# Three products of rounded halves replaced by one plain fp32 product in a mixture-of-experts and scan layer

## What was changed

All matmul operands become plain fp32 (F32): one matmul for each product in place of three, for the gate, both layers, the projections, the shift by `be2` and the output product. All operations that made halves go. The DMAs load weights straight into the tensors that the products read, and ACT takes out their means in place. `h` has two buffers in place of one with its halves. The bias is a 128-row operand with 125 rows of zeros, where it was one of 3 rows; its memset is on POOL. `wgt` has three buffers, and the routing chain has 12 links for 17. The order of calls of all engines is new.

```diff
-        def exact_product(pe, out, lhs, rhs, first, last):
-
-            (lh, ll), (rh, rl) = lhs, rhs
-            pe.matmul(out, lh, rh, start=first, stop=False, skip_group_check=True)
-            pe.matmul(out, lh, rl, start=False, stop=False, skip_group_check=True)
-            return pe.matmul(out, ll, rh, start=False, stop=last, skip_group_check=True)
...
-                exact_product(pe, bank[:], part(xT[r % 2], slice(None), tok), part(w1, slice(None), k, at), k == 0, False)
+                pe.matmul(bank[:], xT[r % 2][:, tok], w1[:, k, at], start=k == 0, stop=False, skip_group_check=True)
...
-            pe.matmul(bank[:], ones3[:], bias3[:, 0, 2 * eh:2 * eh + 2, :].rearrange("r e f -> r (e f)"),
+            pe.matmul(bank[:], ones[:], bias[:, 0, 2 * eh:2 * eh + 2, :].rearrange("r e f -> r (e f)"),
...
-                    m = exact_product(pe, bank[:, (e % 2) * D:(e % 2 + 1) * D], part(hT, slice(None), e, tok),
-                                      part(w2, slice(None), h, slice(e * D, (e + 1) * D)), False,
-                                      e % 2 == 1 and h == KT - 1)
+                    m = pe.matmul(bank[:, (e % 2) * D:(e % 2 + 1) * D], hT[r % 2][:, e, tok], w2[:, h, e * D:(e + 1) * D],
+                                  start=False, stop=e % 2 == 1 and h == KT - 1, skip_group_check=True)
...
-        def x_low(dve, r):
-            dve.wait_ge(S["xhi"], r + 1)
-            dve.tensor_tensor(xT[r % 2][1], px(r)[:], xT[r % 2][0].bitcast(F32), ALU.subtract).then_inc(S["xlo"], 1)
...
-        def h_high(dve, r, e):
-
-            dve.wait_ge(S["relu"], r * 8 + 2 * e + 2)
-            dve.tensor_copy(hT[0][:, e, :], hT32[:, e, :]).then_inc(S["hhi"], 1)
-
-        def h_low(eng, r, e):
-            eng.wait_ge(S["hhi"], r * 4 + e + 1)
-            eng.tensor_tensor(hT[1][:, e, :], hT32[:, e, :], hT[0][:, e, :].bitcast(F32), ALU.subtract)\
-               .then_inc(low_done[r][e // 2], 1)
...
-                act.activation((w1, w2)[layer][0][at], w_raw[layer][at], ACT.Identity, bias=mean).then_inc(w_high[layer], 1)
+                act.activation(w, w, ACT.Identity, bias=mean).then_inc(w_ready[layer][eh], 1)
```

More of the change, by code:

```diff
@@ L26 @@
 BF16 = mybir.dt.bfloat16
-F32R = mybir.dt.float32r
 CORES = 8
@@ L78, in sem @@
             return ctx.enter_context(nc.semaphore(name))
-        def sbr(name, shape):
-            return sb(name + "_hi", shape, F32R), sb(name + "_lo", shape, F32R)
         banks = [ctx.enter_context(nc.psum_tensor(f"bank{i}", [P, BANK], F32)) for i in range(8)]
         x = sb("x", [P, BLOCKS * 2 * D])
[L90 to L93, removed]
+        w1 = sb("w1", [P, KT, E * D])
+        w2 = sb("w2", [P, KT, E * D])
+        gw = sb("gw", [P, KT, E])
         gb = sb("gb", [P, E])
         g2b = sb("g2b", [P, E * D])
-        be2r = sb("be2r", [3 * E, D], F32R)
+        be2s = sb("be2s", [E, D])
         names = ["ar", "ai", "k", "v", "g", "q", "o"]
-        wp = {n: sbr(f"w_{n}", [P, KT, D]) for n in names}
+        wp = {n: sb(f"w_{n}", [P, KT, D]) for n in names}
         rows = sb("rows", [18, P])
-        take_low = sb("take_low", [3 * E, 1])
         cols = sb("cols", [P, 18])
@@ L107, in macaron_kernel @@
         eps2 = sb("eps2", [P, 1])
-        ones3 = sb("ones3", [3, P], BF16)
+        ones = sb("ones", [P, P], BF16)
         zeros = sb("zeros", [P, PT], BF16)
-        bias3 = sb("bias3", [3, 2, E, D], BF16)
+        bias = sb("bias", [P, 2, E, D], BF16)
         keep = sb("keep", [P, 1])
@@ L113, in macaron_kernel @@
         wmeans = sb("wmeans", [P, 2, 2, KT * 2])
-        shared = [sb(f"shared{i}", [P, 2 * E * D]) for i in range(5)]
+        shared = [sb(f"shared{i}", [P, 2 * E * D]) for i in range(4)]
         st_x = sb("st_x", [P, 2, 6])
@@ L121, in macaron_kernel @@
         xf = sb("xf", [P, 2 * D])
-        xT_all = sbr("xT", [P, 2, KT * PT])
-        xT = [tuple(t[:, i] for t in xT_all) for i in range(2)]
+        xT = [sb(f"xT{i}", [P, KT * PT]) for i in range(2)]
         sc = sb("sc", [P, 2, E])
@@ L130, in macaron_kernel @@
         sexp = sb("sexp", [P, 2, E])
-        wnew = sb("wnew", [P, 2, E])
-        whi = sb("whi", [P, 2, E], F32R)
         sden = sb("sden", [P, 2])
         srec = sb("srec", [P, 2])
-        wgt = [sb(f"wgt{i}", [P, 2, E]) for i in range(2)]
-        wsplit = sb("wsplit", [P, 2, 3 * E])
-        wT = sb("wT", [3 * E, PT], F32R)
+        wgt = [sb(f"wgt{i}", [P, 2, E]) for i in range(3)]
+        wT = sb("wT", [E, PT])
         junk = sb("junk", [P, 8, D], BF16)
@@ L147, in macaron_kernel @@
         u = [shared[2 + i][:].rearrange("p (j f) -> p j f", j=2) for i in range(2)]
[L148 to L153, removed]
+        hT = [sb(f"hT{i}", [P, E, KT * PT]) for i in range(2)]
         st_t = sb("st_t", [P, 2, 6])
@@ L160, in macaron_kernel @@
         z = sb("z", [P, 2, D])
-        zT = [sbr(f"zT{i}", [P, KT, PT]) for i in range(2)]
-        yT = sbr("yT", [P, KT, PT])
+        zT = [sb(f"zT{i}", [P, KT, PT]) for i in range(2)]
         def two(name):
@@ L308, in gate_scores @@
             if r == BLOCKS:
-                pe.wait_ge(A["zlo"], BLOCKS)
+                pe.wait_ge(A["zT"], KT * BLOCKS)
             for j in range(2):
                 for k in range(KT):
[L312 to L317, removed]
+                    m = pe.matmul(PG[:, j * E:(j + 1) * E], xT[r % 2][:, k * PT + j * P:k * PT + (j + 1) * P], gw[:, k, :],
+                                  start=j == 0 and k == 0, stop=j == 1 and k == KT - 1, skip_group_check=True)
             m.then_inc(S["gate"], 1)
@@ L344, in weights_transpose @@
             for j in range(2):
-                m = pe.transpose(PG[0:3 * E, j * P:(j + 1) * P], wsplit[:, j, :], ident[:])
+                m = pe.transpose(PG[0:E, j * P:(j + 1) * P], wgt[r % 3][:, j, :], ident[:])
             m.then_inc(S["wtr"], 1)
@@ L355, in shift @@
             for j in range(2):
-                m = pe.matmul(PG[:, j * D:(j + 1) * D], wT[:, j * P:(j + 1) * P], be2r[:],
+                m = pe.matmul(PG[:, j * D:(j + 1) * D], wT[:, j * P:(j + 1) * P], be2s[:],
                               start=(j == 0), stop=(j == 1), skip_group_check=True)
@@ L389, in layer2 @@
             bank = ZB[n % 2]
-            pe.matmul(bank[:], ones3[:], bias3[:, 1, 2 * eh:2 * eh + 2, :].rearrange("r e f -> r (e f)"),
+            pe.matmul(bank[:], ones[:], bias[:, 1, 2 * eh:2 * eh + 2, :].rearrange("r e f -> r (e f)"),
                       start=True, stop=False, skip_group_check=True)
@@ L581, in norm01 @@
             run = 2 * r + j
-            if r < 2 and j == 0:
-                for eh in range(2):
-                    act.wait_ge(w_ready[r][eh], 2 * KT)
             act.wait_ge(S["sq"], run * E + E)
@@ L656, in project @@
         def project(pe, n, b):
+            pe.wait_ge(A["zT"], KT * (b + 1))
+            pe.wait_ge(aw_loaded[n], 16)
             for h in range(KT):
                 for k in range(KT):
-                    m = exact_product(pe, scan_bank(n, b)[:, h * PT:(h + 1) * PT],
-                                      part(wp[n], slice(None), k, slice(h * P, (h + 1) * P)),
-                                      part(zT[b % 2], slice(None), k), h == 0 and k == 0, h == KT - 1 and k == KT - 1)
+                    m = pe.matmul(scan_bank(n, b)[:, h * PT:(h + 1) * PT], wp[n][:, k, h * P:(h + 1) * P], zT[b % 2][:, k],
+                                  start=h == 0 and k == 0, stop=h == KT - 1 and k == KT - 1, skip_group_check=True)
             m.then_inc(A["p_" + n], 1)
         def project_ar(pe, b):
-            if b == 0:
-                pe.wait_ge(aw_ready, len(names))
-            pe.wait_ge(A["zlo"], b + 1)
             if b == 1:
@@ L722, in out_product @@
                 for k in range(KT):
-                    m = exact_product(pe, scan_bank("o", b)[:, j * D:(j + 1) * D],
-                                      part(yT, slice(None), k, slice(j * P, (j + 1) * P)),
-                                      part(wp["o"], slice(None), k),
-                                      j == 0 and k == 0, j == 1 and k == KT - 1)
+                    m = pe.matmul(scan_bank("o", b)[:, j * D:(j + 1) * D], kvc[b % 2][:, k * PT + j * P:k * PT + (j + 1) * P],
+                                  wp["o"][:, k], start=j == 0 and k == 0, stop=j == 1 and k == KT - 1,
+                                  skip_group_check=True)
             m.then_inc(A["wo"], 1)
@@ L745, in norm_t @@
                                   ALU.subtract, ALU.mult).then_inc(A["z"], 1)
-        def z_low(dve, b):
-            dve.wait_ge(A["zev"], KT * (b + 1))
-            hi, lo = zT[b % 2]
-            for k in range(KT):
-                m = dve.scalar_tensor_tensor(lo[:, k], scan_bank("z", b)[:, k * PT:(k + 1) * PT], cols[:, 16 + k:17 + k],
-                                             hi[:, k].bitcast(F32), ALU.mult, ALU.subtract)
-            m.then_inc(A["zlo"], 1)
         def left(dve, b):
@@ L852, in z_high @@
                 act.wait_ge(cols_ok, 1)
```

(231 more changed lines are left out.)

424 lines of the change are left out of this document (139 added, 285 removed).

## What the kernel has to compute

```python
def ffn(x, gate_W, gate_b, W1, b1, g1, be1, W2, b2, g2, be2):   # E = 4 experts, D = 256
    w = softmax(top_2(x @ gate_W + gate_b))
    for each expert e:
        h = relu(layernorm(x @ W1[e] + b1[e]) * g1[e] + be1[e])
        y[e] = layernorm(h @ W2[e] + b2[e]) * g2[e] + be2[e]
    return sum over the two chosen experts of w * y[e], plus x

def attn(x, gamma, wq, wk, wv, wa, wg, wo):                      # 1024 tokens of a sequence
    xn = rmsnorm(x) * gamma
    q, k, v, g, a = xn @ wq, xn @ wk, xn @ wv, xn @ wg, complex(xn @ wa)
    a = sigmoid(abs(a)) * exp(i * angle(a))
    y = scan of  y = a * y_before + k * v   along the tokens
    return (q * real(y) * silu(g)) @ wo

x = x + 0.5 * ffn(layernorm(x))
x = x + attn(layernorm(x))
x = x + 0.5 * ffn(layernorm(x))
```

## The kernel as it stood

| what | value |
|---|---|
| median of 3 runs | 229.76 us (229.66 to 230.06) |
| span of the profiled execution (slowest core, core 2) | 229.3 us |
| spans of the 8 cores | 223.3 to 229.3 us |
| PE busy | 183.0 us (80%), 1113 matmuls |
| DVE busy | 191.9 us (84%) |
| ACT busy | 152.0 us (66%) |
| POOL busy | 91.5 us (40%) |
| chain that ended last, by engine | DVE 34%, PE 20%, issue 4%, ACT 3% |

### Profiler output for the unedited kernel

One profiled execution on the slowest core, in us unless ns is written; L12 is line 12 of the kernel. 1 busy time (PEld: TensorE's weight loads), 2 busy tenths in 40 slices (PEclk: granted clock), 3 DMA queues, 4 the chain that ended last, 5 costly groups with the idle time before them and its releaser, 6 DMA issues.

```text
span 229.3 us, 3541 instructions; the slowest of 8 cores (223.3 to 229.3 us)
## 1 busy us (share of the span) xinstructions
PE 183.0 (80%) x1113; PEld 145.3 (63%) x1113; DVE 191.9 (84%) x424; ACT 152.0 (66%) x459; POOL 91.5 (40%) x104
## 2 busy tenths in 40 slices
PE   5269679899899899898999564691296999999790
PEld 3256357577767577786888454691285867668580
DVE  3288749798998999999999988999999776856985
ACT  3362568876986798697967759467560246788742
POOL 6600000136587518169849640452405310000991
PEclk9958775999999999999999999798578899999978
DMA  5589400000000000000000000000000000000002
GB/s 149 132 222 324 144 1 3 0 0 0 3 0 3 3 0 0 1 3 0 1 3 0 1 3 0 0 0 0 0 3 0 0 1 0 4 0 0 3 23 69
DMA packets 6650, 6.30 MB, mean 27 GB/s; under 512 B 1066, under 2 KB 6504, under 8 KB 6632
## 3 DMA queue, kind: packets, MB, share of 16 engines
q1 hardware_dynamic: 6520, 6.06, 9.2%
q10 hardware_dynamic: 16, 0.01, 0.0%
q0 software_dynamic: 96, 0.01, 0.0%
HBM read 5.54 MB, written 0.52 MB: 26 GB/s over the span
## 4 chain that ended last, share of the span: by engine, by line
DVE 34%; PE 20%; issue 4%; ACT 3%; DVEq 1%; ACTq 0%
PE bank L246 6%; DVE x L541 5%; PE bank L247 4%; PE bank L248 4%; DVE kvb L803 4%; DVE phi L781 3%; DVE kvc L803 3%; DVE shared L508 2%; PE bank L373 2%; DVE sqa L776 2%; DVE phi L788 2%; DVE hT_hi L487 2%; DVE hT_lo L491 1%; DVE sqa L786 1%; ACT junk L573 1%
## 5 line engine op out<-in xcount | busy, mean ns | idle before, releaser
L573 ACT ACTIVATE junk<-bank 128x256 bf16<-128x256 f32 x96 | 35.9, 383 | 21.1 <-PE bank L338 13.0
L246 PE MATMUL bank<-w_hi,hT_hi 128*128 128x256 f32 x96 | 30.0, 313 | 0.0
L247 PE MATMUL bank<-w_lo,hT_hi 128*128 128x256 f32 x96 | 27.3, 285 | 0.0
L248 PE MATMUL bank<-w_hi,hT_lo 128*128 128x256 f32 x96 | 27.3, 285 | 0.0
L246 PE MATMUL bank<-w_hi,xT_hi 128*128 128x512 f32 x48 | 22.8, 475 | 3.5 <-ACT shared L590 3.5
L266 PE MATMUL bank<-zeros 128*128 128x256 bf16 x160 | 22.9, 307 | 2.4 <-POOL zeros L1120 2.4
L602 ACT ACTIVATE shared<-bank,cols 128x256 f32<-128x256 f32 x48 | 23.8, 566 | 1.2 <-PE bank L373 1.1
L246 PEld LDWEIGHTS bank<-w_hi,hT_hi 128*128 128x128 f32 x96 | 18.5, 193 | 6.1 <-issue 6.1
L626 POOL TENSOR_TENSOR shared<-shared,alpha 128x256 f32<-128x256 f32 x7 | 5.6, 801 | 40.0 <-DVE alpha L531 36.2
L266 PEld LDWEIGHTS bank<-zeros 128*128 128x128 bf16 x160 | 17.0, 110 | 6.1 <-POOL zeros L1120 2.4
L247 PE MATMUL bank<-w_lo,xT_hi 128*128 128x512 f32 x48 | 20.0, 417 | 0.0
(11 more groups left out here) (223 smaller groups left out, 571.0 us busy)
## 6 DMA issues: line engine op xcount, KB each, us to landing
shared<-in_L_ffn_W SPq DMA_DIRECT2D x8, 256.0 KB, 4.9
x<-in_x SPq DMA_DIRECT2D x4, 256.0 KB, 7.0
g2b<-in_L_ffn_g SPq DMA_DIRECT2D x1, 512.0 KB, 7.0
out_x<-x SPq DMA_DIRECT2D x4, 128.0 KB, 1.7
sqa<-in_L_attn_wa SPq DMA_DIRECT2D x1, 256.0 KB, 6.2
sqb<-in_L_attn_wa SPq DMA_DIRECT2D x1, 256.0 KB, 6.5
mag<-in_L_attn_wk SPq DMA_DIRECT2D x1, 256.0 KB, 6.7
phi<-in_L_attn_wv SPq DMA_DIRECT2D x1, 256.0 KB, 6.5
```

The costliest lines, as they stand in the source:

```text
L246: pe.matmul(out, lh, rh, start=first, stop=False, skip_group_check=True)
L247: pe.matmul(out, lh, rl, start=False, stop=False, skip_group_check=True)
L248: return pe.matmul(out, ll, rh, start=False, stop=last, skip_group_check=True)
L573: act.activation(junk[:, to + e, :], bank[:, e * D:(e + 1) * D], ACT.Square, accum_out=sums[:, e:e + 1]).then_inc(signal, 1)
```

## Measured

Run time went down by 6.7%.

The changed kernel takes 214.32 us (213.53 to 215.65), where the kernel before took 229.91 us on the same chip: a ratio of 0.9326, with a 95% interval of 0.9285 to 0.9366. It is 15.6 us faster; I had forecast 5.5 us slower.

What follows compares the result with a forecast made beforehand. TensorE and VectorE were taken as about equally loaded in the first FFN, VectorE as bounding the scan, mostly TensorE the second FFN. Sum: 10 - 6 - 3 + 4.5 = +5.5 us, predicted 235.5 us, range 226 to 245.

Steps and rivals of the forecast that it cites:

- A plain product costs four of the halves' passes: Every exact product: plain fp32 estimated as four passes, 0.92 us at 512 columns and 0.45 at 256, against 0.70 and 0.34.
- The rival: All products: plain ones go at the transpose's rate, VectorE's relief counts in full, about 215 us; any speedup over 0.2% got 0.25.
- lower bound: Price of a plain product at the transpose's rate of 0.14 us per 128 columns: 0.54 and 0.27 us.
- The products cost time on the path: TensorE: 10 of 14 us on the path in the first FFN, 7 us in the second, the scan's 10 us hidden.
- relief of rounding: VectorE loses rounding: some 6 us in the scan, about 3 us in the setup, about 2.5 us between second-FFN layers.
- The 6 us that I had put there: Scan: VectorE's path loses some 6 us, while TensorE's 10 us of dearer products stay hidden.
- 4.5 us more: Second FFN: 7 us of dearer products come on and about 2.5 us of rounding between the layers go.

## Afterwards

### Why the prediction was wrong

**The measured outcome and its main cause.** The kernel went from 229.9 to 214.3 us. The largest share is the new order of the calls: the whole change with the calls left in the old order took 228.3 us, so the order brings 14.2 us by the ratios of the times to the kernel before (0.994 and 0.933). It needs a VectorE that rounding no longer fills: with 29 us of idle work put back on VectorE in the new order, the kernel took 227.6 us. The second share is the bias operand of 128 rows: put back to 3 rows alone, the changed kernel took 224.5 us. Against these stands the dearer plain product: with it alone put into the kernel before, the kernel took 240.7 us. Along one path the sum is +11.0 (products), -4.4 (rounding gone), -7.9 (padding), -14.2 (order) = -15.5 us. The shares depend on the path: padding is worth 5.5 us in the kernel before, 7.9 in the old order without rounding and 10.6 in the new order, and the order is worth 14.2 us with the padded bias and 11.5 us with 3 rows.

**A plain product costs four of the halves' passes.** Right in the main. I said 0.92 us for 512 columns and 0.45 for 256, where three passes had cost 0.70 and 0.34; it takes 0.86 and 0.43, so the surcharge on a wide product is 0.16 us, not 0.22. The Trainium skill ("FP8 and Floating Point Precision", TensorE Precision Notes) gives four passes for true fp32. The trace agrees: 0.86 us is 3.7 times the 0.23 us between two passes of the halves. The rival, that it would run at the transpose's rate and the kernel end at about 215 us, is wrong, though the kernel did end at 214.3 us: that is luck. Its rate was misread, too: 0.14 us is a transpose's share of its group's own time, while the starts lie 0.11 us apart (eight in 0.84 us, 193.66 to 194.50 in the trace of before), which would have made a lower bound of 0.42 and 0.21 us.

**The products cost time on the path.** Right in kind, too large in size: I put 10 us of the first FFN and 7 us of the second on the path, 17 us in all, and nothing in the scan. The products alone cost 11.0 us. By the medians of the cores' traces, 6.7 us were there by the first scan (127.4 to 134.1 us), 1.0 came during the scans, and 3.3 behind them. (My +5.5 us on 229.8 us makes 235.3 us, not the 235.5 us that I wrote.)

**Nothing was put down for the bias matmul.** This is the first step that failed. The padding of the bias from 3 to 128 rows stood in the diff, and no term of the sum names it. But in the trace of before it already took 0.32 us to the next start, more than the 0.23 us of a 512-column pass, and the first product after it was late too. With halves, a step fell from 1.92 to 1.62 us when only the rows were padded; with plain products from 2.24 to 1.94 us. Forty-eight steps make 14 us of TensorE's time; put back to 3 rows, the changed kernel lost 10.6 of them. The Trainium skill ("TensorEngine Tiling (Array Packing)", Key Properties) says that changing the tiling mode drains the TensorE. The runs agree, in so far as matmuls on 3 and on 128 rows cost 0.3 us for each excursion and those on equal rows nothing; which mode the 3 rows ran in, no trace shows.

**Nothing was put down for the new order.** This is the second and larger step that failed. I took the sum stage by stage with the old sequence and named 11.5 us for relief of rounding (6 in the scan, 3 in the setup, 2.5 in the second FFN). In the old order the removed rounding, with what goes with it, brought 4.4 us; by the traces 2.5 us of it in the scan and about 1 us ahead of it. TensorE was the other limit: from 45 to 120 us it was busy for 15.0 us of every 15 in the old order (core 0), so VectorE's free time could shorten nothing there.

The order gave TensorE fewer waits and a higher clock. From 14 us on, TensorE of core 0 waited 20.6 us for other engines in the old order and 11.6 us in the new. In the setup its granted clock was 0.50 from 27.0 to 33.5 us in the old order and 1.00 in the new; the same stretch of work (a shift, eight transposes and the first step of layer 1 of the second run) took 6.9 us there (26.84 to 33.73) and 3.9 us here (24.21 to 28.09). Up to 45 us, the mean granted clock was 0.89 or 0.92 on each of the eight cores in the old order and 0.96 or 1.00 in the new. And the second FFN starts ahead of the last scans, since its input is normalized ahead of them. The granted clock is a part of how the order works, and not a rival to it: the order alone was changed.

The scan stage itself did not get shorter: from the first scan to the end of the last it took 45.3 us before and 45.4 after (43.8 us with the old order of calls). The 6 us that I had put there are wrong; the gain lies ahead of it (12.8 us at the first scan) and at its end (a further 4.7 us by the start of the second FFN). The second FFN, for which I had put 4.5 us more, takes 52.6 us for 53.0.

**What is not settled.** No run has the new order with the halves' rounding in its true places. The idle work on VectorE shows that the gain of the order needs its free time, but in the second FFN it stands where rounding would not, so 12.6 us is not the price of rounding there. How much of the order's gain is the clock and how much the waits was not separated by a run. Nor was the order taken apart call by call: of its 14.2 us, 7.0 are there by the second run's first step (36.0 to 29.0 us), 10.1 by the first scan, and 13.3 by the start of the second FFN.

### What to carry to other kernels

When a diff changes the partition count of a small matmul between large ones, price it: look at the distance from its start to the next start, and at the first product behind it. Here the padding alone was worth 5.5 us to the old kernel, at no cost in columns. And when work is taken from an engine that shares the load with another, don't price it by its busy time in the old sequence: freed time counts only as far as the fixed lists let the other engines' inputs come earlier. Here it brought 4.4 us with the old lists, and the new lists 14.2 us more. So read a change that also reorders the lists as two changes.

### What the runs showed of the hardware

- A bf16 matmul of 512 columns on 3 rows between products on 128 rows cost 0.3 us more per step than one on 128 rows of which 125 are zeros: 1.92 against 1.62 us with fp32r products, 2.24 against 1.94 us with fp32 ones. In the kernel before it shows in three places, some 0.1 us each: from the last product's start to the bias matmul's 0.33 us (197.66 to 197.99) where passes lie 0.23 us apart, from there to the next start 0.32 us, and behind the first product again 0.33 us.
- A plain fp32 matmul shows as two instructions of 0.43 us at 512 columns and 0.22 us at 256. Transposes of plain fp32, 128 columns, start 0.11 us apart (eight in 0.87 us).
- At a granted clock of 0.50, that is 1.2 GHz, eight of these transposes took 1.76 us (28.81 to 30.57, changed kernel in the old order) where they took 0.93 us at 1.00 (25.44 to 26.37, changed kernel), and two plain products of 512 columns 3.16 us for 1.72 us.
